# Stores of results moved from GpSimd's queue to SyncE's, behind the last weight load

## What was changed

SyncE stores groups 1 to 7, with one semaphore, behind the last load; GpSimd's loop over the stores and its wait for them go. The function `store` is unchanged.

```diff
-        s_st = [sem(f"result_stored{k}") for k in range(2)]
+        s_st = sem("result_stored")
...
                 out_ring_load(n)
-            for i in range(GROUPS - 2, GROUPS):
-                store(sp, s_st[0], i)
-            sp.wait_ge(s_st[0], 16 * (finished(GROUPS - 1) - finished(GROUPS - 3)))
+            for i in range(1, GROUPS):
+                store(sp, s_st, i)
+            sp.wait_ge(s_st, 16 * finished(GROUPS - 1))
...
                 pool.sem_inc(s_res, 1)
-            for i in range(1, GROUPS - 2):
-                store(pool, s_st[1], i)
-            pool.wait_ge(s_st[1], 16 * finished(GROUPS - 3))
```

## The program it belongs to

```python
pf = _merge(pf) @ Wout_p                      # patch attention, projected
...
wf = _merge(wf) @ Wout_w                      # window attention: 1024 -> 16384 columns
x = wfeat + wf + x                            # (32, 16, 64, 64)

def _L1_conv_ref(x, w1, b1, w2, b2):
    out = jax.nn.relu(_conv2d_same(x, w1, b1))
    return _conv2d_same(out, w2, b2) + x
```

## Where the time went without the edit

| what (core 7, the slowest) | value |
|---|---|
| time of the profiled execution | 448.3 us |
| its span on the slowest core (all cores: 440.9 to 446.6) | 446.6 us |
| mean granted TensorE clock, cores 0 to 3 / 4 to 7 | 0.927 to 0.946 / 0.819 to 0.868 |
| TensorE busy with multiplications | 399.4 us, 89% |
| DMA, mean rate over the span | 309 GB/s, 138.07 MB |
| queue q1, hardware_dynamic (SyncE's) | 136.85 MB, 94.0% of 16 engines' span |
| queue q0, software_dynamic (GpSimd's) | 0.69 MB, 0.4% |
| chain that ended last | PE 47%, DMA 32%, DVE 16% |
| SyncE's wait for VectorE before its first store | 16.7 us, until 429.5 |

### One profiled run, no edit

One profiled execution on the slowest core, in us unless ns is written; L12 is line 12 of the kernel. 1 busy time (PEld: TensorE's weight loads), 2 busy tenths in 40 slices (PEclk: granted clock), 3 DMA queues, 4 the chain that ended last, 5 costly groups with the idle time before them and its releaser, 6 DMA issues.

```text
span 446.6 us, 7990 instructions; the slowest of 8 cores (440.9 to 446.6 us)
## 1 busy us (share of the span) xinstructions
PE 399.4 (89%) x3258; PEld 272.9 (61%) x3258; DVE 228.1 (51%) x501; ACT 147.6 (33%) x416; POOL 45.0 (10%) x84
## 2 busy tenths in 40 slices
PE   1985896999898959989989999949799999999987
PEld 1872673776666837857757668537654744754435
DVE  2589946909539148176264381974365064062221
ACT  1266833315132142142221321423264063061122
POOL 7018000000000000000000000700302020004000
PEclk9997998999998997998888888867788888888888
DMA  8999999999999999999999999999999999999910
GB/s 187 311 332 335 317 323 327 335 322 305 328 332 338 312 328 330 339 318 329 312 336 327 328 321 330 326 333 339 322 332 332 332 332 327 328 330 324 311 71 22
DMA packets 35781, 138.07 MB, mean 309 GB/s; under 512 B 4048, under 2 KB 4736, under 8 KB 35232
## 3 DMA queue, kind: packets, MB, share of 16 engines
q1 hardware_dynamic: 35408, 136.85, 94.0%
q0 software_dynamic: 272, 0.69, 0.4%
q10 hardware_dynamic: 64, 0.02, 0.1%
HBM read 136.49 MB, written 1.05 MB: 308 GB/s over the span
## 4 chain that ended last, share of the span: by engine, by line
PE 47%; DMA 32%; DVE 16%; ACT 2%; issue 2%; SPq 0%; DVEq 0%; ACTq 0%
DMA ring<-in_w_k 25%; PE pb L679 13%; PE pb L889 8%; PE pb L906 8%; DMA out_ring<-in_wout_w 5%; PE pb L739 4%; DVE acc L1398 3%; PE pb L933 3%; DMA x_sb<-in_x 2%; PE pb L730 2%; PE pb L963 2%; PE pb L939 2%; PE pb L664 2%; DVE xc L1311 1%; DVE xc L1294 1%
## 5 line engine op out<-in xcount | busy, mean ns | idle before, releaser
L739 PE MATMUL pb<-ring,xs 128*32 128x256 f32 x1024 | 70.7, 412 | 0.0
L1398 DVE SCALAR_TENSOR_TENSOR acc<-vT,consts,acc 128x528 f32<-128x528 f32 (+1 forms) x64 | 56.5, 883 | 1.7
L906 PE MATMUL pb<-out_ring,wfT 128*32 128x320 f32 x512 | 52.3, 507 | 0.4 <-DMA out_ring<-in_wout_w 0.4
L679 PE MATMUL pb<-fl_hi,w_hi 128*128 128x512 f32 (+1 forms) x176 | 45.4, 404 | 3.6 <-DVE o_sb L1417 1.2
L1386 DVE TENSOR_REDUCE st<-pb 80x4 f32<-80x512 f32 x8 | 5.5, 687 | 78.4 <-PE pb L710 78.4
L739 PEld LDWEIGHTS pb<-ring,xs 128*32 128x32 f32 x1024 | 30.1, 115 | 24.6 <-issue 6.9
L679 PE MATMUL pb<-fl_hi,ring_lo 128*128 128x512 f32 (+1 forms) x192 | 44.3, 375 | 0.0
L679 PEld LDWEIGHTS pb<-fl_hi,w_hi 128*128 128x128 f32 x176 | 32.7, 208 | 17.7 <-issue 8.9
L679 PE MATMUL pb<-fl_lo,w_hi 128*128 128x512 f32 (+1 forms) x176 | 41.1, 378 | 2.0 <-DVE fl_lo L1371 2.0
L679 PEld LDWEIGHTS pb<-fl_hi,ring_lo 128*128 128x128 f32 x192 | 35.4, 198 | 5.3
L1348 DVE TENSOR_TENSOR ring_lo<-ring,w_hi 128x1024 fp32r<-128x1024 f32 x22 | 26.7, 1222 | 22.6 <-ACT w_hi L1047 22.6
(11 more groups left out here) (211 smaller groups left out, 583.3 us busy)
## 6 DMA issues: line engine op xcount, KB each, us to landing
ring<-in_wv_w SPq DMA_DIRECT2D x128, 512.0 KB, 18.9
out_ring<-in_wout_w SPq DMA_DIRECT2D x63, 640.0 KB, 17.4
ring<-in_wqk_w SPq DMA_DIRECT2D x16, 512.0 KB, 18.7
ring<-in_w_k SPq DMA_DIRECT2D x8, 512.0 KB, 18.5
ring<-in_w_q SPq DMA_DIRECT2D x8, 512.0 KB, 18.4
ring<-in_w_v SPq DMA_DIRECT2D x8, 512.0 KB, 17.8
out_p<-in_wout_p SPq DMA_DIRECT2D x4, 1024.0 KB, 13.7
x_sb<-in_x SPq DMA_DIRECT2D x4, 512.0 KB, 8.8
```

The lines of the kernel that those rows point to most:

```text
L679: ins = mm(o, w[:, f * D:f * D + D], t[:, f, :].rearrange("p (g t) -> p g t", t=GT)[:, :, tok], start=k == 0 and f == 0, stop=k == 2 and f ...
L739: ins = mm(banks[B_WV][WT * j:WT * j + WT, 0:256], xs[:, q % (2 * PER_HEAD), :], w[:, 256 * j:256 * j + 256], start=q == 0, stop=q == WVW - 1)
L906: ins = mm(banks[B_OW[i % 2]][WT * j:WT * j + WT, 0:OCOLS], wfT[:, (h % 2) * 4 + h // 2, :], w[:, OCOLS * j:OCOLS * j + OCOLS], start=h == ...
L1398: done(v.scalar_tensor_tensor(out=fo, in0=fi, scalar=consts[:, DWP + t:DWP + t + 1], in1=fo, op0=ALU.mult, op1=ALU.add))
```

## On the chip

Faster: a run takes 0.84% less time than it did.

| | before | after |
|---|---|---|
| median, 7 runs each | 444.92 us (444.07 to 446.73) | 442.51 us (442.15 to 443.82) |
| ratio of the times, 95% interval | | 0.9916 (0.989 to 0.9941) |
| profiled execution, span of its slowest core | 448.3 us, 446.6 | 442.92 us, 441.2 |
| mean granted clock, cores 0 to 3 / 4 to 7 | 0.927 to 0.946 / 0.819 to 0.868 | 0.893 to 0.945 / 0.933 to 0.942 |
| last load (first half): issue, us to landing, landing; mean of 8 cores | 408.3, 20.8, 429.1 | 405.0, 20.0, 425.0 |

The change makes the kernel faster by 0.84% by the ratio with its interval; the medians alone differ by 0.54%. The forecast was built on 445.9 us, the median of three runs of before; the median of all seven is 1.0 us lower.

What follows compares the result with a forecast made beforehand. The prediction took output weight loads and TensorE to bound the stage almost equally. From 445.9 us, 1.2 of the stores' 2.1 us were gained, 0.9 hidden behind TensorE: forecast 444.8 us, range 443.3 to 446.4.

Steps and rivals of the forecast that it cites:

- the mechanism: In the output weight loads: GpSimd's six stores (0.69 MB) sit in between; behind the last load, they let it land earlier.
- 2.1 us: DMA engine time of GpSimd's 0.69 MB of stores at some 325 GB/s; the last loads can land up to this much earlier.
- 1.2 us gained: TensorE's last multiplications by output weights on core 7: through at 431.46 us in place of 432.62; the other 0.9 us hidden.
- don't set the end: Cores at a higher clock may gain the full 2.1 us, but were claimed not to determine the kernel's end.
- what goes when the weights come earlier: TensorE at the last two loads: with the weights there, 16 multiplications end 1.72 us after 429.74, without 0.42 us idle.
- the starting point: Time of the kernel before from which the forecast was built: 445.9 us, the median of three runs.
- 0.43 us for each of SyncE's issues: Six further store issues on SyncE cost about 0.43 us each, 2.6 us, while it would wait anyway.
- the end: The last 14 us (transposes, both convolutions, the last store) don't depend on the loads and stay.
- the feared backlog of stores: Earlier results still in SyncE's queue make the last group's stores land 2 us later, about 447.9 us; slower by over 0.5%: 0.05.

## Afterwards

### Why the prediction was wrong: the core it was read from

The main cause of the gain is that GpSimd's early stores, 0.69 MB, no longer go through the DMA engines ahead of the last weight load, in a stage where TensorE waits for these loads on nearly all cores. With GpSimd's stores only held back until the last load has landed, the ratio to before was 0.9904; with them left out 0.9918; with the change itself 0.9915 and 0.9916; and with loads of the same size issued by GpSimd at the moments of the stores 1.000 (on another chip, where the change itself was not run). Whether the bytes or the software queue that carries them is what disturbs the loads is not decided: with five of the six stores in SyncE's queue ahead of its last four loads the gain was gone too (0.9986), but there the last load was also issued 10.5 us late.

- **Right: the mechanism.** The prediction said that the stores sit between the weight loads and that the last load would land up to 2.1 us earlier. In place of the 22.4 us of cores 0 to 3 before, its first half took 20.0 us from issue to landing after the change.
- **Wrong: "1.2 us gained".** The prediction held that only 1.2 of 2.1 us reach the end, since TensorE, almost as busy as the DMA engines, would be the next limit, and that cores with a higher clock "don't set the end". It read this from core 7 of one execution, whose granted clock was 0.81 in this stage. In 20 further executions of the kernel before, the mean over all cores was 0.934. On cores that are not held at 0.81 in this stage TensorE waits for the loads: 2.9 to 5.2 us between 400 and 430 us on cores 0 to 5 of the very same trace, and 5.7 us between 395 and 425 on core 0 of a second one. After the change it still waits, 1.4 to 4.9 us on all eight cores. So no TensorE limit stands behind the loads there, and the shift of the last landing reaches the end: from landing to end pass 14.4 us on cores 0 to 3 before and 14.3 after. What a core held at 0.81 gains, no run shows. The profile held two hints: its own time, 448.3 us, lay above all three timed runs (444.28 to 446.73), and in this stage six of its eight cores were not held at 0.81.
- **Wrong: what goes when the weights come earlier.** The 1.2 us were the idle 0.42 us and the stretched 16 multiplications ahead of the end (2.46 us in place of 1.72), taken as gone. On the slowest core after the change both are still there: 0.58 us idle and 2.38 us for 16 where 8 take 0.74. The whole chain moved forward with the loads.
- **Wrong in size: "2.1 us".** This is the bytes divided by the rate. Averaged over all cores and runs, a core's span fell by 3.2 us (443.46 to 440.28), and with the stores left out by 3.3. The last load took 2.4 to 2.6 us less from issue to landing (22.4 us against 20.0 and, in a second trace, 19.8). GpSimd's stores begin before the last load is issued (399.5 us against 404.6 on core 0), so they could delay earlier loads too. But the traces don't show that the last load is issued earlier for it: at 405.5 us on cores 0 to 3 before, at 405.0 and 405.9 in two traces of the changed kernel. What makes up the rest stays open.
- **Wrong: the starting point.** The forecast of 444.8 us began from 445.9 us, the median of three runs (less 1.2 it would be 444.7). The median of seven was 444.92, so 1.0 of the 2.3 us between forecast and measurement is not the change. With the full 2.1 us taken off 445.9 the forecast would have been 443.8 us; taken off 444.92 it would have been 442.8, near the measured 442.51.
- **Wrong, without effect: 0.43 us for each of SyncE's issues.** Behind a queue full of loads the issue took 1.5 us (median of core 2) and up to 3.7. Since SyncE had nothing else to do, the kernel without these stores was no faster beyond the noise (440.15 against 440.28 us per core).
- **Right: the end.** The final store landed 1.8 us after its issue in both kernels; the feared backlog of stores was gone by then.

### What to carry to other kernels

When the last load of a stage that waits for loads is what the end hangs on, hold other transfers back until it has landed; results that are ready can wait. Here this was shown for GpSimd's queue, for stores and for loads. Before a share of a saving is written off against a second limit, look whether that limit stands on every core and in the usual execution: compare granted clocks across the dies and the cores in that stage, and the profiled time with the timed ones. Take the starting time from enough runs: three were 1.0 us off, as much as the effect that was forecast. And a store placed in the engine that issues the loads belongs behind the last of them, not between.

### What the runs showed of the hardware

- Two queues don't keep out of each other's way. With GpSimd's six stores among the loads, SyncE's last load took 2.4 to 2.6 us longer from issue to landing (22.4 us against 20.0 and 19.8). With six loads of the same size in their place it took 24.6 us, where the stores gave 22.5 on the same chip. The Trainium skill, page "DMA: Bandwidth & Descriptors", section "Issuing engines are not separate DMA queues", says that transfers started by different engines run on the same 16 DMA engines and interleave. The measurements agree.
- The same 0.69 MB kept the DMA engines for 1.8 us as stores (0.4% of a span of 439.2 us) and for about 3.9 us as loads (1.3% of 441.6 us, less the stores' share). Why the loads take about twice as long was not looked into.
- The stores cost 3.2 us of a core's span where their share at 325 GB/s is 2.1 and their own packets took 1.8. Why it is more stays open.
- SyncE's issue of a store took 0.43 us in the kernel before, where its queue was nearly empty by then, and 1.5 us (median of nine) behind loads that took about 20 us to land. Five stores ahead of the last loads kept SyncE for 11.9 us, 4.2 of them in a wait for VectorE, and the issue of the last load came 10.5 us later.
- The granted clock of a single core fell after it had stood still. On core 1 of before TensorE was busy for 1.9 of the 5 us from 410 to 415, with waits of 1.7 and 1.4 us for the loads; its clock was 0.91 there, 0.50 (1.2 GHz, the lower of its two levels) in the next 5 us, and 0.91 again in the 5 after. The 8 multiplications behind the second wait took 1.30 us, those before it 0.74. So a low clock in one stretch can be the trace of a wait.
